# Splitting the last stage's expert weights inside the attention loop on GpSimd

**Profile.** One profiled execution on the slowest core, in us unless ns is written; L12 is line 12 of the kernel. 1 busy time (PEld: TensorE's weight loads), 2 busy tenths in 40 slices (PEclk: granted clock), 3 DMA queues, 4 the chain that ended last, 5 costly groups with the idle time before them and its releaser, 6 DMA issues.

```text
span 414.3 us, 6910 instructions
## 1 busy us (share of the span) xinstructions
PE 350.9 (85%) x2145; PEld 246.1 (59%) x2147; DVE 283.2 (68%) x689; ACT 217.5 (52%) x541; POOL 189.2 (46%) x186
## 2 busy tenths in 40 slices
PE   5666259999999999999769699877258999999996
PEld 1552156787888878887467244374147756666662
DVE  2767876788878878877493587579798545555441
ACT  0534258677677767778547435261315634444441
POOL 4120025545454545545315800122110299999994
PEclk9867559999999999999977789968556999999999
DMA  6916000000000000000000795000000576666521
GB/s 185 235 21 205 0 0 1 2 2 2 2 0 0 0 0 0 0 0 2 1 2 5 288 329 197 2 0 2 1 0 2 193 273 215 222 208 224 204 101 52
DMA packets 17002, 32.87 MB, mean 79 GB/s; under 512 B 6032, under 2 KB 9808, under 8 KB 16976
## 3 DMA queue, kind: packets, MB, share of 16 engines
q1 hardware_dynamic: 16976, 32.55, 23.9%
HBM read 31.83 MB, written 0.72 MB: 79 GB/s over the span
## 4 chain that ended last, share of the span: by engine, by line
PE 61%; DVE 19%; ACT 9%; issue 6%; DMA 3%; POOL 1%; SPq 0%; DVEq 0%; ACTq 0%; POOLq 0%
PE ps L1020 14%; PE ps L1028 7%; PE ps L857 6%; PE ps L884 5%; PE ps L868 5%; PE ps L976 4%; ACT va_vb L619 4%; DVE ln L1504 2%; DVE negmax L1574 2%; PE ps L968 2%; PE ps L807 2%; DMA pT<-gates_row 1%; PE ps L910 1%; PE ps L834 1%; PE ps L833 1%
## 5 line engine op out<-in xcount | busy, mean ns | idle before, releaser
L504 POOL TENSOR_TENSOR va_vb<-va_vb,rowinv 128x512 f32<-128x512 f32 x64 | 67.2, 1050 | 72.1 <-DVE rowinv L1581 72.1
L619 ACT ACTIVATE va_vb<-ps,negmax 128x256 f32<-128x256 f32 x128 | 59.5, 472 | 11.2 <-DVE negmax L1574 10.9
L1020 PE MATMUL ps<-XS,w3hl 128*128 128x512 f32 x256 | 63.4, 406 | 0.7 <-ACT gT L590 0.7
L733 ACT ACTIVATE wy<-ps 128x512 f32<-128x512 f32 x64 | 38.2, 598 | 45.6 <-PE ps L1020 45.6
L1020 PEld LDWEIGHTS ps<-XS,w3hl 128*128 128x128 f32 x256 | 48.6, 193 | 17.2 <-issue 4.9
L1574 DVE TENSOR_REDUCE negmax<-ps 128x2 f32<-128x512 f32 x64 | 44.0, 688 | 7.8 <-PE ps L857 5.6
L857 PE MATMUL ps<-keys_gates,xcur 128*128 128x256 f32 x256 | 47.4, 308 | 2.2 <-DVE keys_gates L1566 2.2
L857 PEld LDWEIGHTS ps<-keys_gates,xcur 128*128 128x128 f32 x256 | 35.1, 193 | 14.8 <-issue 11.5
L868 PE MATMUL ps<-consts,va_vb 128*128 128x128 f32 x256 | 39.5, 277 | 4.2 <-POOL va_vb L504 2.4
L462 POOL TENSOR_TENSOR xn<-T,lnc 128x512 f32<-128x512 f32 x4 | 4.2, 1042 | 74.0 <-DVE lnc L1512 74.0
L868 PEld LDWEIGHTS ps<-consts,va_vb 128*128 128x128 f32 x256 | 29.7, 147 | 9.8 <-POOL va_vb L504 4.8
(11 more groups left out here) (323 smaller groups left out, 727.9 us busy)
## 6 DMA issues: line engine op xcount, KB each, us to landing
pT<-gates_row SPq DMA_DIRECT2D x18, 512.0 KB, 4.8
vproj<-gates_row SPq DMA_DIRECT2D x16, 512.0 KB, 5.4
gate_row_keys<-gates_row SPq DMA_DIRECT2D x14, 512.0 KB, 4.9
early<-in_f_in SPq DMA_DIRECT2D x1, 2048.0 KB, 8.8
consts<-in_consts SPq DMA_DIRECT2D x1, 816.0 KB, 4.9
x<-in_x SPq DMA_DIRECT2D x1, 512.0 KB, 3.7
w2raw<-in_f_in SPq DMA_DIRECT2D x1, 512.0 KB, 3.5
out<-in_f_out SPq DMA_DIRECT2D x1, 512.0 KB
```

Source lines behind the costliest of these rows:

```text
L504: gp.tensor_tensor(prob[:, n % 4], prob[:, n % 4], rowinv[:, n % 4, :].unsqueeze(2).broadcast_to([P, U, N]), ALU.mult).then_inc(S("p_scale ...
L619: ins = act.activation(prob[:, n % 4, u, :], ps[:, 1 + n % 2, u * N:(u + 1) * N], ACT.Exp, bias=negmax[:, n % 4, u:u + 1], accum_out=rowsu ...
L733: act.activation(act_out[:, kk % 2, :], ps[:, 2 * (kk % 3), :], ACT.Silu).then_inc(S("f3_act"), 1)
L1020: mm = pe.matmul(ps[:, 2 * (kk % 3) + w, :], w3hl[:, s, e, w * HID:(w + 1) * HID], XS[:, c * CHUNK:(c + 1) * CHUNK], start=(s == 0), stop= ...
```

**Starting point.**

| what | value |
|---|---|
| time, median of 3 runs | 418.89 us (418.32 to 419.47) |
| the profiled execution's own time | 416.06 us |
| span of the profile | 414.3 us |
| granted TensorE clock, mean | 0.897 |
| PE busy | 350.9 us (85%) |
| PEld busy | 246.1 us (59%) |
| DVE busy | 283.2 us (68%) |
| ACT busy | 217.5 us (52%) |
| POOL busy | 189.2 us (46%) |

**Task.**

```python
x = _L0_conv_ref(x, ...)              # non-local block with batch norm
x = _L1_conv_ref(x, ...)              # binary 3x3 and 1x1 convolutions
t = _to_tokens(x)                     # (8, 256, 64)
t = t + _L2_attn_ref(_ln_t(t), ...)   # softmax attention, 8 heads
t = t + _L2_ffn_ref(_ln_t(t), ...)    # 8 experts, gelu, two of them gated in
t = t + _L3_attn_ref(_ln_t(t), ...)   # Haar far field, near diagonal
t = t + _L3_ffn_ref(_ln_t(t), ...)    # 16 experts, silu(h1) * h2, two of them gated in
x = _from_tokens(t, x)
```

```python
h1 = jnp.einsum('bsd,edh->bseh', x, w1)
h2 = jnp.einsum('bsd,edh->bseh', x, w2)
hidden = jax.nn.silu(h1) * h2
```

**Patch.** The split moves into GpSimd's attention steps. In steps k = 4 to 8 of each round of the loop, one expert is cast between the two row scalings and subtracted behind the second; the sixteenth expert is done in the tail, at k = 2 of the last round. The operations are on 128 x 256 elements in place of 128 x 1024, and in the loop the expert's place comes from a register.

```diff
--- before.py
+++ after.py
@@ -48,6 +48,8 @@
 EPS_BN, EPS_LN, EPS_VAR, EPS_L2 = 1e-5, 1e-5, 1e-6, 1e-8
 PAIRS = G * HEADS // 2
 NEWTON = (J - 1) * PAIRS
+SPLIT_A_ROUND = EXP3 // (J - 1)
+assert SPLIT_A_ROUND * (J - 1) == EXP3 - 1
 HIDDEN_SCORE = -30000.0
 
 VECS = ["bpg", "bt", "bw", "gamma", "beta", "b11", "b12", "b13", "b21", "b22", "b23",
@@ -512,14 +514,32 @@
                 gp.tensor_tensor(nsZ[:], con("fold"), nscoef[:, s, 1:2].broadcast_to([P, C]),
                                  ALU.mult).then_inc(S("nsz_ready"), 1)
 
+            def split_high_of(e):
+                gp.tensor_copy(w3hl[:, 0, e], w3raw[:, e]).then_inc(S("w3_high"), 1)
+
+            def split_low_of(e):
+                gp.tensor_tensor(w3hl[:, 1, e], w3raw[:, e], w3hl[:, 0, e].bitcast(F32),
+                                 ALU.subtract).then_inc(S("w3_split"), 1)
+
             def step(j, k, there):
-                if not isinstance(j, int):
+                in_loop = not isinstance(j, int)
+                if in_loop:
                     newton_z(j, k - 2)
+                i = k - 4
+                so_far = j * SPLIT_A_ROUND + i if in_loop else EXP3 - 1
+                expert = bass.ds(so_far, 1) if in_loop else slice(so_far, so_far + 1)
+                splits = (in_loop and 0 <= i < SPLIT_A_ROUND) or (not in_loop and j == J - 1 and k == 2)
                 if there(k + 1):
                     scale_rows(j, 2 * k + 2)
+                    if splits:
+                        split_high_of(expert)
+                        gp.wait_ge(S("w3_high"), so_far + 1)
                     scale_rows(j, 2 * k + 3)
+                    if splits:
+                        split_low_of(expert)
 
             gp.wait_ge(S("consts_loaded"), 16)
+            gp.wait_ge(S("w3_loaded"), 16)
             attention_steps(gp, step)
 
         @block.gpsimd
@@ -546,8 +566,6 @@
                                  ALU.add).then_inc(S("t_biased"), 1)
             attention_pool(gp)
             ln_pool(gp, 1)
-            gp.wait_ge(S("gates_ready"), 1)
-            split_weights(gp, w3hl, w3raw, [slice(e, e + 4) for e in range(0, EXP3, 4)], "w3_loaded", "w3_high", "w3_split")
             ln_pool(gp, 2)
             l3_pool(gp)
             ln_pool(gp, 3)
@@ -1028,7 +1046,7 @@
                 pe.matmul(ps[half, bank, :], out3[:, e, :], hid[kk % RING], start=False,
                           stop=False, skip_group_check=True).then_inc(S("f3_out_chunk"), 1)
 
-            pe.wait_ge(S("w3_split"), EXP3 // 4)
+            pe.wait_ge(S("w3_split"), EXP3)
             for kk in range(2):
                 hidden(kk)
             gates_pe(pe, 1)
```

**Outcome.** Slower: a run takes 1.4% more time than it did.

| kernel | median, us | lowest to highest | ratio to before, 95% interval |
|---|---|---|---|
| before | 419.18 | 418.32 to 419.50 (4 runs) | |
| with the change | 424.58 | 420.85 to 426.98 (4 runs) | 1.0138 [1.0096, 1.0180] |

The change made the kernel slower by 1.4%, 5.4 us by the medians.

What follows compares the result with a forecast made beforehand. The prediction took VectorE, TensorE and GpSimd, holding each other up through nsZ, to bound the attention loop. From 418.9 us, 8.5 us more in the loop and 1.8 us back in the first expert stage gave 425.6 us, range 420.5 to 430.5.

Steps and rivals of the forecast that it cites:

- the two terms: About 8.5 us more in the attention loop, and 1.8 us back in the first expert stage.
- That the cast hides and the subtraction does not: Attention loop: the cast, about 0.3 us, hides where GpSimd waits for rowinv; the subtraction, 0.6 us, pushes nsZ out.
- The size in the loop: Attention loop: the subtraction delays nsZ in 15 of 24 steps, 15 x 0.55 = about 8.5 us more.
- the term for the address: Attention loop: perhaps 0.05 to 0.1 us for the subtraction's register-indexed address, on top of its 0.6 us.
- The relief in the first expert stage: Start of the first expert stage: without the split's 14.4 us on GpSimd, VectorE's second pair of gate products gives back 1.8 us.
- The other side: Attention loop: TensorE sets the pace, the subtraction hides in VectorE's 0.60 us; about 417.2 us; faster by over 0.3%: chance 0.08.
- the forecast's own opening: Attention loop: VectorE, TensorE and GpSimd hold each other up, so what delays nsZ delays the whole step.

**Why the prediction was right.**

The forecast was 425.6 us (420.5 to 430.5); measured were 424.6 us against 419.2 us, slower by 1.4% [1.0%, 1.8%]. Where the loss arises and why was forecast rightly; of the two terms one was somewhat too large, and the other came out at its size in part by the clock.

**The main cause.** GpSimd's subtraction of one expert, 0.73 us, stands in the attention loop between the second row scaling and the next step's nsZ. VectorE needs nsZ for nsY, and behind nsY, in its order, stand the key's low part and the next reciprocal of the row sums, which GpSimd's next row scaling waits for. TensorE's second set of transposes waits for nsY. Before the change TensorE set the pace, and its transposes began 0.05 to 0.31 us after the end of nsY. In fifteen of the 24 steps the subtraction made nsY later than that, and the loop went from 104.9 to 112.4 us. With the same subtraction moved behind nsZ and nothing else changed, the loop took 104.8 us and the kernel 416.9 us.

**That the cast hides and the subtraction does not.** Right. Ahead of the second row scaling GpSimd still idled 0.46 us after the cast of 0.40 us; with the casts alone added to it the loop took 104.9 us, as in the kernel before. VectorE's wait for nsZ rose from 8.8 to 18.9 us in total, and fell to 8.9 us when the subtraction stood behind nsZ. The Trainium skill, "TensorE: Matmul & The Clock Gate", section "Architectural detail: the array is 16× 32×32, not 1× 128×128", says that VectorE and GpSimd take their instructions strictly in order; the traces agree, as nsZ starts when the subtraction ends (97.76 plus 0.73 us, then 98.45 us) though it doesn't need its result.

**The size in the loop.** The forecast was 15 x 0.55 us, put at 8.5 us (the product is 8.25), from 0.6 us for a subtraction, up to 0.1 us for its address from a register, and 0.1 to 0.2 us absorbed. The loop lost 7.5 us, 0.50 us for each. The operation took 0.73 us, as a quarter of the work takes more than a quarter of the time, and 0.23 us of it was absorbed, so two small misses of opposite sign cancelled in part. No run shows the term for the address: the fifteen subtractions with a place from a register took 0.733 us on average, the sixteenth, with a fixed place, 0.731 us. What is absorbed differs from step to step: in the first round a step of 4.67 us grew by 0.38 us, one of 4.27 us by 0.69 us and the first, of 4.69 us, by 0.72 us, so that one figure for all was only a mean.

**The relief in the first expert stage.** The forecast was 1.8 us back, from VectorE's second pair of gate products, which the split had slowed from 1.28 to 3.06 us. The direction is right, and the size was met in part by luck. In four traces without the overlap of split and products, those products end sooner and TensorE, which waited 0.79 us for them in the kernel before, starts its outputs behind them 0.7 to 1.3 us earlier. The forecast took the whole 1.8 us of the pair as the stage's. The stage did get shorter by 1.8, 1.8 and 2.3 us in three of these traces (41.1 to 39.3, 39.3 and 38.8 us), but 0.5, 1.1 and 1.4 us of it are the same outputs and biases at a higher granted clock (0.74, 0.86 and 0.94 against 0.66). In the fourth, the first trace of the changed kernel, the clock was 0.50 for ten microseconds and the stage took 43.4 us. Less work on GpSimd was not needed: with four subtractions still behind the first gates, but finished at 232.3 us, 1.4 us ahead of the first product, the stage took 39.3 us. One point was not foreseen: the first gate row came 11.3 to 11.9 us after the gates in all four of these traces, and 10.4 us in the one trace of the kernel before, so the first product itself started later. What held the row isn't shown.

**The other side.** The case named as the strongest for a faster kernel was that TensorE sets the pace of a step and the subtraction hides in VectorE's 0.60 us of idle time, with 417.2 us at the end. Its condition held in the kernel before: from 94 to 104 us the chain of work that ended last was TensorE's alone, and TensorE was busy 103.2 of the loop's 104.9 us. What failed is the conclusion. VectorE's 0.60 us were the wait for nsZ itself, so a later nsZ lengthened them instead of using them; how much later nsY may come is set by TensorE, whose transposes began 0.05 to 0.31 us after its end. A delay of 0.73 us is far more. So the forecast's own opening, in which the way through nsZ already held every step, was not the state before the change but the one after it. The 416.9 us came when the subtraction stood where GpSimd idled, behind nsZ.

**What to carry to other kernels.**

Idle time on an engine is room only between two particular instructions, and an engine that sets the pace now may have another chain close behind it. Before filling a gap, look at who waits for the instruction behind the new one and how long that one could still be late: here 0.73 us ahead of nsZ cost 0.50 us a step, and the same 0.73 us behind nsZ cost nothing. Work taken out of a stage helps if it overlapped something it slowed, and here ending it before that started gave as much as taking it out (39.3 us in both traces). And where the granted clock differs from run to run, compare stages at like clocks before calling a difference the change's.

**What the runs showed of the hardware.**

- A quarter of the elements took more than a quarter of the time on GpSimd: the subtraction 2.39 us undisturbed for 128 x 1024 and 0.73 us for 128 x 256, the cast 1.04 and 0.40 us. An estimate from the two sizes: about 0.2 us of each instruction doesn't shrink with it (0.73 - 256 x (2.39 - 0.73) / 768 = 0.18 us; 0.19 us for the cast).
- GpSimd's row scalings kept their 1.04 us and VectorE's operations in the loop their durations with 16.9 us more of GpSimd's work between them (nsY 350 ns before and after). The slowing by overlap showed only where VectorE's operation read two operands from SBUF, the gate products.
- The same kernel, in two executions, was granted a clock of 0.50 for ten microseconds and 0.93 for seven of the same outputs and biases, and its first expert stage took 43.4 and 38.8 us. What decides between the two isn't shown.
